# Two mixture-of-experts stages: from all experts on every row to rows scattered by expert

## The chip, the cores and the metric

The kernel runs on one core of one Trainium2 chip. The metric is device time in microseconds (us) of one execution; three executions of the kernel before took 1199.82, 1202.41 and 1206.64 us, median 1202.41 us. The core has a matmul engine (PE, with its weight load PEld), a vector engine (DVE), a scalar engine (ACT), a general engine (POOL) and a queue engine (SP); each takes its own instructions in order, and they meet only through semaphores. DMAs are started by the instruction streams of SP, ACT or POOL.

## The reference, cut to what matters

`x` is 8 batches of 512 rows of 128 channels, float32. Four residual layers follow each other, and the second and the fourth are the same mixture of experts with the same weights:

```python
x = x + rwkv(layernorm(x))
x = x + ffn(layernorm(x), router_w, w1, w2)
x = x + attention(layernorm(x))
x = x + ffn(layernorm(x), router_w, w1, w2)

def ffn(x, router_w, w1, w2):              # w1: 8 x 256 x 128, w2: 8 x 128 x 256
    tokens = x.reshape(-1, 128)            # 4096 rows
    topv, topi = top_k(tokens @ router_w.T, 2)
    w = softmax(topv)                      # gate: w at the two experts, 0 at the other six
    for e in range(8):
        h = gelu(tokens @ w1[e].T)
        out = out + gate[:, e:e + 1] * (h @ w2[e].T)
```

Only two of the eight gates of a row are not zero.

## The kernel before, in words

`program` (L2206) runs four stages one after the other in the same core: `rwkv_phase`, `moe_phase("moe0")`, `attention_stage`, `moe_phase("moe1")`. `x` stays in SBUF the whole time, row `t*128+p` of a batch on partition `p`. Each stage is one block with one hand-written instruction list per engine, and ends with a barrier of the engines. `load_rest` (L146) is what SP does during the first stage: it loads the rest of `x`, the expert weights and the attention weights.

`moe_phase` (L1713) works through 64 units `g` = (batch `b` of 8, expert `e` of 8). The batch stands transposed (channels on partitions, 512 rows along the free axis). To keep float32 accuracy with cheap one-pass matmuls, `x`, `w1`, half of `w2` and half of the hidden values are split into a rounded high part and a low rest (float32r). A unit is

- `up(g)` (L1874): for each half `k` of the 256 hidden values three float32r matmuls of 512 columns (L1885 to L1887);
- `gelu(g)` (L1970) on ACT: three activations of 128x512 (L1975, L1976, L1978);
- `low_hidden(g)` on DVE (L2130): the low rest of half of the hidden values;
- `down(g)` (L1889): one true float32 matmul of 512 columns, which the trace shows as two records (L1897), and three float32r ones (L1901 to L1903);
- `weigh(g)` and `accumulate(g)` on DVE (L2099, L2108): times the gate of each row, and summed over the experts.

Around this, a table `WHEN` places the preparation of later batches between the units: layer-norm statistics and scale (`Norm.statistics` L205 to L214, the power on POOL L230, `Norm.scale` L224), `turn` (four PE transposes, L1858), ACT's copies (L1955, L1958), `route` (L1866), the chain of small DVE operations that finds the two largest logits and their gates (`gates`, L2047 to L2084, one after the other through a semaphore), `fold` (L1871), and SP's trip of the gates through DRAM, which brings them to all partitions (L1833, L1839). `turn_out` (L1911) and `add` (L2113) transpose a batch's sum back and add it to `x`; in the last stage SP stores the batch (L1829). PE runs two units ahead of `down` with `up`, over double buffers in PSUM. `keep_busy` (L1916) multiplies without use in front of and behind the stage.

In the last part of the attention stage, `round_weights` (ACT, L1310) and `split_weights` (DVE, L1568) split the weights again for `moe1`, six pieces each.

## Time and profile before

| what | value |
|---|---|
| median of three runs | 1202.41 us (1199.82 to 1206.64) |
| profiled execution: its time, its span | 1206.71 us, 1205.0 us |
| PE busy, share of the span | 1078.1 us, 89% |
| DVE, ACT, POOL busy | 913.4, 656.2, 272.6 us |
| first transposes of `moe0`, of attention, of `moe1` | 289.93, 509.83, 986.92 us |
| mean granted TensorE clock | 0.951 of full speed |

A busy PE is a PE with at least one matmul in the pipe; the ends of matmuls are modelled, so the distance from start to start of neighbours in the timeline says more than their durations. Idle time of an engine that sets no end costs nothing.

### The profile page before, as it was taken

How to read it: one execution, taken by the hardware profiler on the slowest of the kernel's cores; microseconds unless marked ns; L12 is line 12 of the kernel's file. 1: busy time of each engine (PE TensorE's matmuls, PEld its weight loads, DVE VectorE, ACT ScalarE, POOL GpSimd, SP SyncE). 2: the span in 40 equal slices, each digit the busy share in tenths (PEclk: the TensorE clock that was granted, in tenths of full speed). 3: DMA queues.
4: the chain of work that ended last, by engine and by line, in shares of the span. 5: the costliest groups of instructions: out<-in, count | busy, mean ns of one | idle time of the engine just before them, and what ended most of it. 6: DMA issues, size and time to landing. Idle time of an engine off the chain costs nothing. (4 is left out here: it accounts for less than half of the span.)

```text
span 1205.0 us, 16367 instructions
## 1 busy us (share of the span) xinstructions
PE 1078.1 (89%) x5230; PEld 642.1 (53%) x5230; DVE 913.4 (76%) x1927; ACT 656.2 (54%) x1205; POOL 272.6 (23%) x300
## 2 busy tenths in 40 slices
PE   4889889978999999877789988999899989999998
PEld 1223333324666767534456555666556646667675
DVE  3778899995887777767777887778876738877776
ACT  1233444445655555487657675666755655555553
POOL 1455556551000000113112222222322220000000
PEclk9788899898999999989789998989999999999999
DMA  5000000000322322059778878678677203323320
GB/s 204 0 1 1 0 0 1 0 1 1 126 85 81 113 90 71 4 127 300 220 215 212 217 194 202 163 203 214 157 195 189 59 1 101 111 82 113 123 89 18
DMA packets 57487, 129.06 MB, mean 107 GB/s; under 512 B 9152, under 2 KB 11200, under 8 KB 56128
## 3 DMA queue, kind: packets, MB, share of 16 engines
q1 hardware_dynamic: 55360, 127.54, 38.2%
q8 instruction: 41, 0.67, 0.3%
q10 hardware_dynamic: 2048, 0.53, 0.2%
q14 instruction: 38, 0.31, 0.1%
HBM read 88.72 MB, written 36.70 MB: 104 GB/s over the span
## 5 line engine op out<-in xcount | busy, mean ns | idle before, releaser
L1554 DVE TENSOR_REDUCE attn_maxima<-attn_ps_p 128x1 f32<-128x512 f32 (+3 forms) x235 | 145.8, 636 | 60.1 <-PE attn_ps_p L1030 51.8
L1975 ACT ACTIVATE moe_hidden<-moe_ps_h 128x512 f32<-128x512 f32 x128 | 76.5, 598 | 144.3 <-PE moe_ps_y L1903 142.3
L1472 POOL TENSOR_SCALAR_AFFINE_SELECT attn_probs<-attn_probs 128x512 f32<-128x512 f32 x128 | 87.3, 718 | 292.2 <-ACT attn_probs L1283 292.2
L2099 DVE TENSOR_TENSOR moe_gated<-moe_ps_y,moe_gate_all 128x512 f32<-128x512 f32 x106 | 73.1, 689 | 72.0 <-issue 44.0
L1025 PE MATMUL attn_ps_p<-attn_stack 96*128 96x384 f32 (+3 forms) x341 | 118.0, 388 | 10.4 <-DVE attn_maxima L1554 10.3
L1073 PE MATMUL attn_ps_q<-attn_stack 128*128 128x128 f32 (+3 forms) x343 | 106.5, 374 | 6.1 <-DVE attn_maxima L1554 2.6
L609 POOL TENSOR_TENSOR rwkv_rs<-rwkv_recept,rwkv_state 128x512 f32<-128x512 f32 x64 | 76.0, 1187 | 106.7 <-DVE rwkv_state L691 106.7
L1554 DVE TENSOR_REDUCE attn_maxima<-attn_ps_t 128x1 f32<-128x384 f32 (+3 forms) x117 | 74.4, 636 | 30.2 <-PE attn_ps_t L1030 28.6
L691 DVE TENSOR_TENSOR_SCAN rwkv_state<-rwkv_decay,rwkv_kv 128x512 f32<-128x512 f32 x64 | 91.5, 1430 | 3.2
L2130 DVE TENSOR_TENSOR moe_hidden_low<-moe_hidden,moe_hidden_high 128x512 fp32r<-128x512 f32 x128 | 87.7, 685 | 6.8 <-ACT moe_hidden_high L1976 6.4
L1098 PE MATMUL attn_ps_o<-attn_probs,attn_v_ones 128*32 128x512 f32 (+3 forms) x1024 | 83.0, 443 | 0.6 <-POOL attn_probs L1472 0.6
L1025 PEld LDWEIGHTS attn_ps_p<-attn_stack 96*128 96x128 f32 x341 | 66.4, 207 | 21.5 <-DVE attn_maxima L1554 15.9
L1978 ACT ACTIVATE moe_hidden<-moe_ps_h 128x512 f32<-128x512 f32 x128 | 77.0, 601 | 0.2 <-PE moe_ps_h L1887 0.2
L2108 DVE TENSOR_TENSOR moe_total<-moe_total,moe_gated 128x512 f32<-128x512 f32 x112 | 76.4, 682 | 0.3
L1976 ACT ACTIVATE moe_hidden_high<-moe_ps_h 128x512 fp32r<-128x512 f32 x128 | 75.7, 591 | 0.0
L1073 PEld LDWEIGHTS attn_ps_q<-attn_stack 128*128 128x128 f32 x343 | 60.0, 198 | 27.6 <-issue 13.4
L230 POOL TENSOR_TENSOR attn_rstd<-attn_var_eps,minus_half 128x4 f32<-128x4 f32 x16 | 16.5, 1032 | 243.8 <-DVE attn_var_eps L214 243.8
L1278 ACT ACTIVATE attn_probs<-attn_ps_q 128x512 f32<-128x512 f32 x85 | 51.2, 602 | 33.6 <-PE attn_ps_q L1073 27.6
L358 PE MATMUL rwkv_ps_p<-rwkv_xf,mixing_in_w 128*128 128x512 f32 (+1 forms) x80 | 51.6, 731 | 17.4 <-POOL rwkv_xf L603 17.3
L1897 PE MATMUL moe_ps_y<-moe_hidden,value 128*128 128x512 f32 x128 | 65.4, 592 | 0.2 <-ACT moe_hidden L1978 0.2
L1897 PE MATMUL moe_ps_y<-moe_hidden,experts_in_w 128*128 128x512 f32 x128 | 65.4, 592 | 0.2 <-ACT moe_hidden L1978 0.2
L1025 PE MATMUL attn_ps_t<-attn_stack 96*128 96x512 f32 (+3 forms) x171 | 59.7, 381 | 6.1 <-DVE attn_maxima L1554 6.0
(280 smaller groups left out, 2592.0 us busy)
## 6 DMA issues: line engine op xcount, KB each, us to landing
moe_gate_all<-moe_gates SPq DMA_DIRECT2D x128, 256.0 KB, 5.1
attn_kept<-parts SPq DMA_DIRECT2D x32, 768.0 KB, 4.5
attn_stack<-attn_kept SPq DMA_DIRECT2D x128, 192.0 KB
attn_stack<-attn_kept SPq DMA_DIRECT2D x128, 96.0 KB
value<-attn_values SPq DMA_DIRECT2D x35, 256.0 KB, 4.1
attn_values<-attn_early SPq DMA_DIRECT2D x2, 1792.0 KB, 5.7
attn_values<-attn_probs SPq DMA_DIRECT2D x2, 1792.0 KB, 11.0
experts_in_w<-in_w SPq DMA_DIRECT2D x2, 1024.0 KB, 10.3
```

What stands on the lines that cost most here:

```text
L609: tt(rs[:, n, :], recept[:, s, :], state[:, n, 0:T], ALU.mult).then_inc(rs_ready, 1)
L691: nc.vector.tensor_tensor_scan(state[:, n, 1:T + 1], decay[:, s, :], kv[:, n % 2, :], 0.0, ALU.mult, ALU.add).then_inc(state_ready, 1)
L1025: return mm(tiles(m)[:, i, :], stack[0][q][0:ROWS, h + i, t * P:(t + 1) * P], stack[1][q][0:ROWS, h + i, 0:(t + 1) * P], **flags)
L1073: return mm(ps_h[n % 3][:, at:at + width], stack[1][q][:, h, j * P:(j + 1) * P], stack[0][q][:, h, j * P:T], start=True, stop=True)
L1098: last = mm(ps_o[32 * hh:32 * hh + 32, j * P:T], v_ones[:, b % 2, j, 4 * g + hh, :], probs[:, g % 2, hh, at:at + width], start=(g % 2 == 0 ...
L1472: nc.gpsimd.affine_select(out=tile, in_=tile, compare_op=ALU.is_ge, fill=0.0, base=0, pattern=[[0, 4], [1, P]], channel_multiplier=-1).the ...
L1554: nc.vector.tensor_reduce(maxima[:, u % 2, h:h + heads, t], tiles, AX_X, ALU.max).then_inc(g_free, 1)
L1897: mm(ps_y[s][:], w2_cols[:, second], hidden[:, s, T:], start=True, stop=False)
L1975: fn(hidden[:, s, 0:T], ps_h[s][0][:], ACT.Gelu)
L1978: fn(hidden[:, s, T:], ps_h[s][1][:], ACT.Gelu).then_inc(gelu_done, 1)
L2108: tt(total[:, b % 2, :], total[:, b % 2, :], gated[:, g % 3, :], ALU.add).then_inc(summed, 1)
L2130: tt(hidden_low[:, s, :], hidden[:, s, 0:T], hidden_high[:, s, :].bitcast(F32), ALU.subtract).then_inc(low_ready, 1)
```

## The change

Both expert stages are replaced. Each row now goes only through its two experts, in three parts one after the other.

Part A, per batch `c`: layer norm writes each normalized row twice, into `sent[c % 3]`, rows of 130 words (128 channels, an id, a gate). `turn`, `route` and a longer `gates` follow as before; then PE counts with small bf16 matmuls (`rank`) which place each row gets in the region of its expert, DVE turns that into row numbers (`give_places`), and POOL sends the rows with 8 indirect DMAs of 128 rows (`send`) into `buffer`, a DRAM tensor with a region of 4096 rows for each of the 8 experts. SP has filled that buffer with padding rows during the first stage (`prefill`, 2 x 17.1 MB). After the eighth batch DVE makes a table of 72 blocks of 128 slots (`make_table`): which expert, and where the block starts.

Part B, 36 units of two blocks: SP reads a block's start from the table into a register and loads the block; PE transposes it, multiplies in plain float32 with the `w1` columns at a register-chosen offset, ACT takes one gelu of 128x512, PE transposes the hidden values back, multiplies with `w2` at the same kind of offset, DVE weighs with the gate, and POOL sends each block's 128 results by an indirect DMA to `results` in DRAM.

Part C: SP fetches each batch's two result rows side by side, DVE adds them and adds the sum to `x`.

The weight splitting is gone from both places, and so are `keep_busy`, `fold`, the trip of the gates and `turn_out`. `clear_released` clears semaphores on SP in attention.

```diff
+    def prefill(self, sp, pad):                      # called at the end of load_rest
+        pad = pad.rearrange("p c -> (p c)").unsqueeze(0)
+        for phase, buffer in self.buffer.items():
+            rows_of, filled = buffer.rearrange("(n p) c -> n (p c)", p=P), self.prefilled[phase]
+            blocks = NE * REGION // P
+            sp.dma_start(rows_of[0:blocks], pad.broadcast_to([blocks, P * ROW])).then_inc(filled, 16)
...
         @block.sync
+            sp.wait_ge(table_ready, 2)
+            for s in range(3):
+                sp.wait_ge(scattered[s], sent_before[s] + all_sent[s])
+            for n in range(BLOCKS):
+                if n >= SLOTS:
+                    sp.wait_ge(returned[n % HELD], returned_before + 16 * ((n - SLOTS) // HELD + 1))
+                at = nc.sync.value_load(row_i[0:1, n:n + 1])
+                sp.dma_start(blocked[:, n % SLOTS, :], buffer[bass.ds(at, P), :]).then_inc(landed[n % SLOTS], 16)
+            for s in range(HELD):
+                sp.wait_ge(returned[s], returned_before + ALL_RETURNED)
+            for b in range(NB):
+                if b >= 2:
+                    sp.wait_ge(added, b - 1)
+                source = results[b * 2 * T:(b + 1) * 2 * T].rearrange("(t p k) c -> p t (k c)", p=P, k=2)
+                sp.dma_start(combined[:, b % 2], source).then_inc(fetched[b % 2], 16)
...
         @block.tensor
+            def up(i):
+                columns = [nc.tensor.value_load(column_i[0:1, n:n + 1]) for n in (2 * i, 2 * i + 1)]
+                pe.wait_ge(blockT_ready, i + 1)
+                if i >= 2:
+                    pe.wait_ge(gelu_done, i - 1)
+                for q in range(2):
+                    last = mm(ps_u[i % 2][:, q * HT:(q + 1) * HT], blockT[:, i % 2, q * P:(q + 1) * P],
+                              w1[:, bass.ds(columns[q], HT)], start=True, stop=True)
+            def down(i, columns):                    # four matmuls of 128 columns
+                        last = mm(ps_y[i % 2][:, q * C:(q + 1) * C], hiddenT[:, i % 2, n * P:(n + 1) * P],
+                                  w2[:, bass.ds(columns[q] + k * C, C)], start=(k == 0), stop=(k == HC - 1))
+            for c in range(NB):
+                if c + 1 < NB:
+                    turn(c + 1)
+                    route(c + 1)
+                rank(c)
+            pe.wait_ge(table_ready, 2)
+            for i in range(-3, UNITS):
+                if i + 3 < UNITS:
+                    turn_block(i + 3)                # two transposes
+                if 0 <= i + 2 < UNITS:
+                    columns[i + 2] = up(i + 2)
+                if 0 <= i + 1 < UNITS:
+                    turn_hidden(i + 1)               # four transposes
+                if i >= 0:
+                    down(i, columns.pop(i))
...
         @block.gpsimd
+            def send(c):
+                pool.wait_ge(indexed, c + 1)
+                for t in range(TC):
+                    for k in range(2):
+                        pool.indirect_dma_start(buffer, bass.IndirectOffsetOnAxis(ap=index[:, c % 3, k, t:t + 1], axis=0),
+                                                sent[c % 3][:, t, k, :], None).then_inc(scattered[c % 3], 16)
+            norm.on_pool(pool, 1)
+            norm.on_pool(pool, 2)
+            pool.wait_ge(prefilled[phase], 32)
+            for c in range(NB):
+                send(c)
+                if c + 3 < NB:
+                    norm.on_pool(pool, c + 3)
+            for i in range(UNITS):
+                give_back(i)                         # two indirect DMAs of 128 rows
...
         @block.vector
+            for c in range(NB):
+                if c + 1 < NB:
+                    scale(c + 1)                     # waits for scattered of batch c - 2
+                gates(c)
+                if c + 2 < NB:
+                    norm.statistics(v, c + 2)
+                give_places(c)
+            make_table()
+            for i in range(-1, UNITS):
+                if i + 1 < UNITS:
+                    take_hidden(i + 1)               # copy of 128x512 out of PSUM
+                if i >= 0:
+                    weigh(i)                         # 128x256; waits for returned of 8 blocks before
+            for b in range(NB):
+                add(b)
```

## Rows read from the trace of the kernel before

**Rows 1.** The page: the span, and each engine's busy time.
```profile
span 1205.0 us, 16367 instructions
PE 1078.1 (89%) x5230; PEld 642.1 (53%) x5230; DVE 913.4 (76%) x1927; ACT 656.2 (54%) x1205; POOL 272.6 (23%) x300
```

**Rows 2.** Stretches: start:end length, busy (count) by engine, PE clock, DMA share, GB/s.
```profile
0.00:290.00 290.00, 240.13 (x683) 82.89 (x684) 230.70 (x347) 108.83 (x171) 141.74 (x123) 0.90 0.06 22
290.00:510.00 220.00, 211.20 (x850) 148.21 (x851) 169.89 (x464) 117.74 (x236) 8.80 (x9) 0.99 0.24 78
987.00:1205.00 218.00, 206.66 (x842) 145.65 (x842) 164.00 (x442) 114.04 (x229) 7.05 (x7) 1.00 0.28 88
```

**Rows 3.** Timeline of PE inside one batch: start, length, instruction.
```profile
335.93 1.02 PE L1897 MATMUL moe_ps_y<-moe_hidden,experts_in_w 128*128 128x512 f32 x2
337.02 0.40 PE L1902 MATMUL moe_ps_y<-moe_hidden_high,moe_w_high 128*128 128x512 f32 x1
337.26 0.40 PE L1903 MATMUL moe_ps_y<-moe_hidden_low,moe_w_high 128*128 128x512 f32 x1
343.45 0.60 PE L1911 MATMUL moe_ps_t<-identity,moe_total 128*128 128x128 f32 x4
343.81 0.49 PE L1885 MATMUL moe_ps_h<-moe_x_high,moe_w_high 128*128 128x512 f32 x1
```

**Rows 4.** Groups by shape, 330 to 480 us: count, busy us and mean ns, idle before.
```profile
L2130 DVE TENSOR_TENSOR moe_hidden_low<-moe_hidden,moe_hidden_high 128x512 fp32r<-128x512 f32 x46 | 31.5, 684 | 2.0 <-ACT moe_hidden_high L1976 2.0
L1976 ACT ACTIVATE moe_hidden_high<-moe_ps_h 128x512 fp32r<-128x512 f32 x46 | 27.2, 590 | 0.0
```

**Rows 5.** Timeline of PE at the end of the first stage.
```profile
287.72 1.16 PE L436 MATMUL rwkv_ps_s<-mixing_in_w,rwkv_z 128*128 128x128 f32 x8 [0.82 <-DVE rwkv_z L674]
```

**Rows 6.** Timeline at the start of `moe1`, PE and DVE.
```profile
986.92 0.63 PE L1858 MATMUL moe_ps_t<-identity,soft 128*128 128x128 f32 x4 [1.04 <-PEq L771]
990.47 0.19 DVE L2047 COPY moe_logits<-moe_ps_r 128x32 f32<-128x32 f32 x1 [0.49 <-PE moe_ps_r L1866]
993.79 0.22 DVE L2084 TENSOR_TENSOR moe_gate<-moe_first,moe_second 128x32 f32<-128x32 f32 x1
994.50 0.87 DVE L205 BATCH_NORM_STATS2 attn_stats<-x_rows 128x6 f32<-128x128 f32 x4
996.03 0.16 DVE L214 TENSOR_TENSOR attn_var_eps<-attn_inner,attn_gap_square 128x4 f32<-128x4 f32 x1
997.33 1.12 DVE L224 TENSOR_SCALAR soft<-x_rows,attn_mean,attn_rstd 128x128 f32<-128x128 f32 x4 [1.13 <-POOL attn_rstd L230]
```

**Rows 7.** POOL's groups by shape, whole span.
```profile
L609 POOL TENSOR_TENSOR rwkv_rs<-rwkv_recept,rwkv_state 128x512 f32<-128x512 f32 x64 | 76.0, 1187 | 106.7 <-DVE rwkv_state L691 106.7
L230 POOL TENSOR_TENSOR moe_rstd<-moe_var_eps,minus_half 128x4 f32<-128x4 f32 x8 | 8.1, 1008 | 152.2 <-DVE moe_var_eps L214 152.2
```

**Rows 8.** SP's issue of DMAs, line L1839: ns min/median/max; its landing in us.
```profile
L1839 SPq DMA_DIRECT2D moe_gate_all<-moe_gates x128: 319/432/1124, 301.6 to 1163.9; - x128
DMA to landing us min/median/max: 3.0/5.1/7.0
```

**Rows 9.** PE's register instructions of the first stage's loop (L487), ns min/median/max.
```profile
L487 PEldq FUSED_REGOPS  x2: 68/68/68, 66.2 to 131.8; - x2
```

**Rows 10.** SP's own waits: total us, times, longest.
```profile
SPq L1839 <- DMA moe_gates<-moe_gate_rows: 18.0, 16, 2.9
```

**Rows 11.** DMAs: issues, KB each, median us to landing.
```profile
x_rows<-in_x SPq DMA_DIRECT2D x1, 512.0 KB, 3.6
moe_gates<-moe_gate_rows SPq DMA_DIRECT2D x16, 16.0 KB, 1.4
```

**Rows 12.** Timeline at the end of `moe0` and of the kernel.
```profile
508.56 0.69 DVE L2113 TENSOR_TENSOR x_rows<-x_rows,moe_ps_t 128x512 f32<-128x512 f32 x1 [0.75 <-PE moe_ps_t L1911]
509.83 0.63 PE L976 MATMUL attn_ps_t<-identity,attn_xn 128*128 128x128 f32 x4 [0.45 <-PEq L1747]
1201.85 0.69 DVE L2113 TENSOR_TENSOR x_rows<-x_rows,moe_ps_t 128x512 f32<-128x512 f32 x1 [0.75 <-PE moe_ps_t L1911]
```

More of the change, by code:

```diff
@@ L143, in _, with __init__, dram, load_rest @@
             pool.wait_ge(rows.started, 1)
-def load_rest(sp, aps, rows, experts, attention):
+class Dispatch:
+    def __init__(self, nc, ctx):
+        def dram(name, shape):
+            return nc.dram_tensor(name, shape, F32, kind="Internal").ap()
+        self.buffer = {phase: dram(f"{phase}_buffer", (NE * REGION + P, ROW)) for phase in ("moe0", "moe1")}
+        self.scattered = [ctx.enter_context(nc.semaphore(f"scattered{s}")) for s in range(3)]
+        self.returned = [ctx.enter_context(nc.semaphore(f"returned{s}")) for s in range(HELD)]
+        self.results = dram("expert_results", (2 * REGION, C))
+        self.prefilled = {phase: ctx.enter_context(nc.semaphore(f"{phase}_prefilled")) for phase in ("moe0", "moe1")}
+    def prefill(self, sp, pad):
[4 more added lines that the diff above has]
+            sp.dma_start(rows_of[0:blocks], pad.broadcast_to([blocks, P * ROW])).then_inc(filled, 16)
+            sp.dma_start(rows_of[blocks:blocks + 1], pad).then_inc(filled, 16)
+def load_rest(sp, aps, rows, experts, attention, dispatch):
     sel = aps["selections"]
@@ L150, in load_rest, with clear_released @@
     sp.dma_start(rows.codes[:], aps["codes"]).then_inc(rows.rest_loaded, 16)
-    experts.load(sp, aps["router"], aps["w1"], aps["w2"])
+    experts.load(sp, *(aps[n] for n in EXPERT_SHAPES))
     attention.load(sp, aps["attn_weights"], sel[:, 64 + P:64 + 2 * P], sel[:, 64 + 7 * P:64 + 8 * P], aps["lambda_raw"])
+    dispatch.prefill(sp, aps["pad"])
+def clear_released(nc, engine):
+    free = sorted(set(nc.released_uncleared_semaphores) & set(nc.free_semaphores))
+    starts = [n for n in free if n - 1 not in free]
+    ends = [n for n in free if n + 1 not in free]
+    for first, last in zip(starts, ends):
+        engine.sem_clear(range(first, last + 1))
 def wait_apart(engine, semaphore, value, passed):
@@ L1905, in turn_out @@
-            def turn_out(b):
-                pe.wait_ge(summed, (b + 1) * (NE - 1))
-                pe.wait_ge(x_low_ready, min(b + 3, NB - 1) + 1)
-                if b >= 1:
-                    pe.wait_ge(added, b)
-                for t in range(TC):
-                    last = nc.tensor.transpose(ps_t[:, t * P:(t + 1) * P], total[:, b % 2, t * P:(t + 1) * P], ident[:])
-                last.then_inc(out_turned, 1)
-            def keep_busy(out, times):
-                for _ in range(times):
-                    mm(out[:], ident[:], x[:, 0:T], start=True, stop=True)
+                if c >= 1:
+                    pe.wait_ge(placed, 2 * c)
@@ new lines, in gelu @@
+            def gelu(i):
+                act.wait_ge(up_done, i + 1)
+                if i >= 2:
+                    act.wait_ge(hidden_turned, i - 1)
+                fn(hidden[:, i % 2, :], ps_u[i % 2][:], ACT.Gelu).then_inc(gelu_done, 1)
+            nc.scalar.preload_act_table_set("gelu_and_others")
+            take_x(0)
+            for c in range(NB):
+                if c + 1 < NB:
+                    take_x(c + 1)
+                halve_gap(c)
+            for i in range(-3, UNITS - 2):
+                if i + 3 < UNITS:
+                    take_block(i + 3)
+                if i + 2 >= 0:
+                    gelu(i + 2)
@@ new lines, in add @@
+            def add(b):
+                v.wait_ge(fetched[b % 2], 16 * (b // 2 + 1))
+                rows_of = x[:, b * T:(b + 1) * T].rearrange("p (t c) -> p t c", t=TC)
+                one, two = (combined[:, b % 2, :, k * C:(k + 1) * C] for k in range(2))
+                tt(one, one, two, ALU.add).then_inc(paired, 1)
+                v.wait_ge(paired, b + 1)
+                tt(rows_of, rows_of, one, ALU.add).then_inc(added, 1)
+            norm.statistics(v, 1)
+            loads.wait(v)
```

662 lines of the change are left out of this document (266 added, 396 removed).

## The prediction, made before any run of the changed kernel

> **What bounds the kernel now.** I read the page's engine table first: PE is busy 1078 of 1205 us, so PE is the suspect [rows 1]. Then the stretches stage by stage: in both expert stages PE is busy 96% and 95% of the time at a granted clock of 0.99 and 1.00, DVE 77% and 75%, POOL next to nothing (8.8 and 7.1 us), DMA a quarter [rows 2]. So here PE is the bound, and DVE has room. The reader is to see in [rows 3] how densely it runs: one-pass matmuls of 512 columns follow each other at 0.24 us, and a float32 one takes 337.02 - 335.93 - 0.24 = 0.85 us. A unit of (batch, expert) has nine one-pass matmuls and one float32: 9 x 0.24 + 0.85 = 3.0 us, 64 units 192 us, and with transposes and routing the stage's 220 us. From the first transpose of `moe0` to that of attention it is 509.8 - 289.9 = 219.9 us, and `moe1` has 1205.0 - 986.9 = 218.1 us [rows 6, 12]. These two are what the change replaces. The rest (rwkv, attention) keeps its work.
>
> **The change, part by part.** Work on PE falls: 72 blocks instead of 4096 rows x 8 experts. But three parts that used to overlap now stand one behind the other, and new engines carry them.
>
> *The indirect DMA (POOL).* There are 64 sends and 72 returns a stage. The trace has no such operation. From below: SP needs 0.43 us to issue a plain DMA [rows 8], and POOL's smallest arithmetic, 512 elements, takes 1.01 us [rows 7]. From above: an issue that holds POOL until the packets land, 3.0 us, the least landing in [rows 8]. I take 1.2 us, near POOL's passes (1.01 and 1.19 us), because POOL must make 128 addresses in software; I keep 1.0 and 2.0 as likely ends, 3.0 as the far one.
>
> *Part A, routing.* Start: 990.47 - 986.92 = 3.6 us from the transposes to the logits, as before [rows 6]; but ahead of gates(0) DVE does statistics of batch 1 (996.19 - 994.50 = 1.7 us), waits 1.1 us for POOL's power and scales, so gates start at about 4.8. Scaling now writes each row twice: 4 x 128x256 instead of 4 x 128x128. The 1.12 us for four grow by 4 x 128 elements; DVE passes 512 elements in 0.68 us [rows 4], so about 0.55 us more, 1.7. Gates: 994.01 - 990.47 = 3.5 us. Statistics 1.7. Placing: five small dependent operations at the 0.22 us spacing of the gates, 1.1. The sum is 8.0 us a batch on DVE. The counting matmuls hide under the statistics. First batch placed at 4.8 + 3.5 + 1.7 + 1.1 = 11 us.
> POOL per batch: 8 x 1.2 = 9.6, and five times 1.0 for the power [rows 7]. This is more than DVE's 8.0, so POOL sets part A. The third scaling on waits for a batch's rows to have landed, some 2 us after the issue (1.4 us is the median for a small store [rows 11]); DVE's slack of 2.6 us covers nearly all of it, I add 2 us. A = 11 + 8 x 9.6 + 5 + 2 = 95 us. The table (a dozen small operations) hides under the last sends. Landing of the last: 2.
>
> *Part B, 36 units.* PE: two block transposes and four hidden ones at (343.81 - 343.45) / 4, about 0.11 us each [rows 3]: 0.66. `up`: two float32 matmuls of 256 columns, half of 0.85 each: 0.85. `down`: four of 128 columns; [rows 5] shows four of these (eight records) in 1.16 us including the last one's drain, about 0.24 each: 0.97. Together 2.5 us. At the clock of rwkv's stretch, 0.90, where PE is loaded but not packed [rows 2], 2.8.
> On top come two register loads a unit in PE's own stream, not shown in the trace. From below: 0.07 us, a register operation in the loop [rows 9], and nothing if the sequencer runs ahead. From above: a memory round trip, 18.0 / 16 = 1.1 us [rows 10], 2.2 a unit. I take 0.8 a unit, between, because PE's queue of issued matmuls can hide only part. Unit = 3.6 us, B = 130.
> Beside it: POOL 2 x 1.2 = 2.4; ACT a 256-wide copy and a 512-wide gelu, 0.35 + 0.6; DVE a 512-wide copy and a 256-wide product, 0.68 + 0.4 [rows 4]; SP 2 x (0.43 + a register load of up to 1.1) = 3.1 at worst. All below 3.6, so PE sets it. The buffer loop: a block's load waits for the return 16 blocks (8 units, 29 us) earlier. From load to return: landing 3, four units of pipeline 14, weigh 0.4, sends 2.4, landing 2: 22 us. It fits, but if a unit shrank to 2.6 us it would be 18 against 21, so this is late next.
> Filling before the first `down` is regular: register load and issue 1, landing 3, transposes, copy, `up`, gelu, transposes, copy 4: 8 us. Draining: weigh, two sends, landing: 5.
>
> *Part C, combining.* Eight fetches of 512 KB; a load of 512 KB lands in 3.6 us [rows 11]. Two buffers: each period is (3.6 + 0.43 + two DVE passes of 0.68 and a step, 1.5) / 2 = 2.8 us. 8 x 2.8 + 3.6 for the first = 26 us. Before, this work lay under the units; now nothing covers it. `moe1` adds the last store, 2.5 us (1205.0 - 1202.5 [rows 12]).
>
> *What costs nothing, and under what.* The prefill moves 2 x 17.1 MB on SP's queue while rwkv moves almost none (22 GB/s over 290 us, its loads [rows 2]). `moe0`'s half must land in the 290 us, which needs 60 GB/s; the loads of 0.5 MB in 3.6 us run at 146 GB/s. So rwkv hides it with 170 us to spare. The twelve splitting operations that attention loses lie on ACT and DVE at 0.59 and 0.68 us: at most 7 us, and mostly beside PE's work there; zero taken. Semaphore clearing: zero. The loss of `keep_busy` lets PE enter attention at the low clock: a few matmuls, inside the rounding.
>
> **Sum.** A 95 + 2, fill 8, B 130, drain 5, C 26: 266 us a stage. `moe0`: 266 - 220 = +46. `moe1`: 266 + 2.5 - 218 = +50.5. On the profiled execution's own 1206.7 us: 1303.2. The median of the runs is 4.3 us below that execution: 1299 us.
>
> On the register load the Trainium skill (DMA: Bandwidth & Descriptors, "Latency and other measured facts") gives a floor of about 600 ns for a `tensor_load`. By it two loads in a unit would cost 1.2 us fully exposed, a unit 4.0 us, each stage 14 us more; no row here shows it.
>
> **The rivals.**
> *Everything new is cheap: faster.* The place is PE's stream in part B and POOL's in part A. If an indirect DMA takes 1.0 us and register loads are run ahead of, at the full clock, then A = 11 + 64 + 5 + 2 = 82 (DVE's 8 x 8.0 + 11 gives 75, no more), B = 36 x 2.5 = 90, fill, landing, drain and combining 2 + 8 + 4.5 + 26: 212.5 us, -7.5 and -3: 1192 us by the median. It decides at a stage of 219 us: with the transfers at 1.0 a unit must be under 2.7 us. For it speaks that PE's work drops from 192 to 90 us and that the least POOL pass is 1.0; against it that everything must come out low at once. Chance 0.14.
> *POOL becomes the bound throughout.* At 2.0 us a transfer A = 11 + 128 + 5 + 2 = 146, B = 72 x 2 = 144, drain 7: 333 us, +113 and +117.5: 1433 us. It speaks for it that POOL is slow at everything in [rows 7] (1.19 us where DVE takes 0.68), against it that issuing 128 descriptors in SP's queue costs 0.43. It decides above 1.8 us in B and at 1.0 in A. Chance 0.17.
> The skill has a rule that would make this worse (SBUF — State Buffer, "SBUF: two separate sides"): transfers that POOL issues starve while DVE is in a two-port mode, 620 ns becoming about 3100. The large copies here leave PSUM, and DVE's 0.68 us for 512 elements [rows 4] is one element a cycle's pace, so I see only tiny candidates in part A; by the rule's ratio the 1.2 us would be 6 us where they meet.
> *PE stays at the low clock in part B.* Gaps at register loads keep PE from 2.4 GHz; in the rwkv stretch the grant averaged 0.90 with PE busy 83% [rows 2]. At 1.2 GHz a unit is 5.0 + 0.8 = 5.8 us, B 209, stage 345: +125 and +129.5, 1457 us. Chance 0.08.
> *The prefill isn't there in time,* so POOL waits ahead of the first send. Below 60 GB/s for the DRAM-to-DRAM copy; at 40, 17.1 MB take 428 us: about +130 on the forecast, 1430 us. Against it stand 146 GB/s in [rows 11]. Chance 0.03.
>
> **How the numbers follow.** The forecast, PE at 3.6 us a unit with POOL close behind, has 0.58. Its own range, with transfers from 1.0 to 1.6 us and units from 2.8 to 4.4: 1225 to 1375. The range given is 1190 to 1430: the faster rival's centre and the POOL rival's are its ends, so half of each (0.07 and 0.09) and most of the other two lie outside. A difference of 0.5% (6 us) is about what a measurement of this kernel can tell. Faster: 0.14, the rival. Same: 0.03, the narrow strip between. Slower: 0.58 + 0.17 + 0.08 + 0.03  = 0.86, less that strip: 0.83.
>
> **What would show it.** Right: part A about 95 us long with POOL full and PE almost idle; part B about 130 us with `down` starting every 3.6 us, PE's idle marked as issue ahead of `up`; some 26 us in which only SP and DVE work; rwkv and attention unchanged within 5 us. Wrong: `down` held by `returned` or `landed` (the buffer loop), POOL waiting for DVE in part A, a stage below 219 us, or a longer rwkv stage from the prefill's traffic.

## The result, and the profile after

The changed kernel takes 1312.64 us in the median of ten runs (1306.29 to 1321.7), the kernel before 1205.56 us (ten runs, 1198.17 to 1213.81). The ratio is 1.0888, 95% interval 1.0846 to 1.0930: the change makes the kernel almost 9% slower. The profiled execution took 1304.47 us. The page of the changed kernel begins so; it answers to [rows 1]:

```profile
span 1302.6 us, 17881 instructions
PE 927.5 (71%) x5108; PEld 562.3 (43%) x5108; DVE 789.0 (61%) x1787; ACT 506.3 (39%) x913; POOL 538.9 (41%) x578
```

Every engine but POOL has less to do than before, PE by 151 us, and the kernel is 98 us longer. So the work became smaller and the path longer. Where the time stands, by stretches (columns as in [rows 2]): the first stage, part A of `moe0` from its first send on, its part B, the end of the stage with combining in it, and attention.

```profile
0.00:289.00 289.00, 238.52 (x683) 80.60 (x684) 230.92 (x348) 108.83 (x171) 141.89 (x125) 0.90 0.44 140
299.60:385.60 86.00, 19.05 (x107) 16.04 (x107) 44.88 (x240) 4.95 (x13) 67.20 (x69) 0.50 0.15 49
399.50:527.00 127.50, 102.79 (x623) 82.42 (x620) 39.49 (x71) 32.04 (x66) 67.19 (x69) 1.00 0.24 65
527.00:563.00 36.00, 4.86 (x9) 2.31 (x10) 18.14 (x60) 1.97 (x3) 7.00 (x8) 0.55 0.50 135
557.40:1030.60 473.20, 420.06 (x2858) 265.10 (x2859) 345.37 (x670) 312.71 (x566) 115.23 (x163) 0.94 0.71 183
```

The first stage keeps its busy times while the prefill moves 140 GB/s beside it (22 before), and ends within 1 us of where it ended. Attention takes 473.2 us (477.1 before). In part A POOL is busy 67 of 86 us and PE stands at the lower clock (0.50); in part B PE is at full clock with 103 of 127.5 us busy, so neither PE nor POOL (67) fills it; at the end DVE works 18 of 36 us and nobody else much.

A table from the two profiles' timelines. Part A runs from the first transpose to the end of the last send, the fill from there to the first `down`, B to the end of the last `down`, the drain to the first fetch, C to the next stage's first transpose or to the end.

| us | A | fill | B | drain | C | stage | before |
|---|---|---|---|---|---|---|---|
| predicted | 95 | 10 | 130 | 5 | 26 | 266 | |
| `moe0` | 96.7 | 14.0 | 126.9 | 6.2 | 24.7 | 268.5 | 219.9 |
| `moe1` | 96.8 | 13.4 | 126.2 | 6.3 | 29.2 | 271.9 | 218.1 |

The two stages grew by 48.6 and 53.8 us, 102.4 together; attention gave 3.9 back and the first stage 1.0. That is the 97.6 us between the spans. The last two differences say little: in the thirteen traces that hold the changed kernel or a variant of it, where the code of these two stages is the same, the first stage ends between 284.0 and 294.6 us and attention takes 467.9 to 490.4 us.

What POOL does in part A, grouped (busy and mean ns, then idle before):

```profile
L1982 POOL DMA_INDIRECT moe_buffer<-sent,moe_index x64 | 62.0, 969 | 19.4 <-issue 19.4
L283 POOL TENSOR_TENSOR moe_rstd<-moe_var_eps,minus_half 128x4 f32<-128x4 f32 x5 | 5.2, 1044 | 0.1
```

An indirect DMA of 128 rows holds POOL for 0.97 us, and 0.30 us follow in which it waits for nothing that the profile shows: 19.4 / 64. So one costs 1.27 us, and 64 of them with five powers are 81.4 + 5.2 = 86.6 us: the part is POOL alone, from its first send (10.7 us after the stage's start) to its last.

Part B, PE's timeline over one unit:

```profile
449.91 1.13 PE L1892 MATMUL moe_ps_u<-experts_in_w,moe_blockT 128*128 x4 [0.85 <-ACT moe_blockT L1955]
450.88 0.60 PE L1902 MATMUL moe_ps_h<-identity,moe_hidden 128*128 128x128 f32 x4
451.31 1.33 PE L1912 MATMUL moe_ps_y<-experts_in_w,moe_hiddenT 128*128 x8
452.48 0.38 PE L1883 MATMUL moe_ps_x<-identity,moe_blocked 128*128 128x128 f32 x2
453.70 1.13 PE L1892 MATMUL moe_ps_u<-experts_in_w,moe_blockT 128*128 x4 [0.84 <-ACT moe_blockT L1955]
```

A unit takes 3.79 us here and 3.60 in the mean of 36. Ahead of these `up` PE idles 0.85 us; over part B it is 23.4 us in 32 waits. The releaser named is ACT's copy. But the copy ahead of the first of these `up` ended at 449.47 us (449.10 + 0.37), 0.44 us before it, and by the order of the program it holds the blocks of the unit after; PE's own wait instruction takes 0.05 us there. What came last is PE's own instruction stream. These are its instructions that are no matmuls, by line (ns min/median/max, then the forms): L1887 loads the registers, L1892 is `up`, L1912 `down`.

```profile
L1887 PEldq TENSOR_LOAD <-moe_column_i x144: 297/303/496, 392.2 to 1259.9; - x144
L1892 PEldq FUSED_REGOPS  x288: 37/94/165, 393.1 to 1261.1; - x144
L1892 PEldq SEQ_ASSERT  x144: 18/18/28, 393.3 to 1261.0; - x144
L1912 PEldq FUSED_REGOPS  x576: 37/74/177, 399.0 to 1266.4; - x192
L1912 PEldq SEQ_ASSERT  x288: 18/18/18, 399.2 to 1266.3; - x144
```

A unit has two loads (0.3 to 0.5 us each), and ahead of each of its six matmuls with a register address two register operations and a bound check. In this unit of the trace `up`'s second matmul is 0.40 us behind the first in the stream, and `down`'s four stand 0.36 to 0.42 us apart, where a float32 matmul of 128 columns (two records) needs 0.22 us of PE. From the first load of a unit to the end of what stands between the loads and the first matmul it is 0.82 to 0.97 us.

### The profile page after: what moved, and what is told of

Read it like the earlier page. It is cut to its first block and busy times, and to the rows that moved or that the text cites. A ratio compares the mean times of both kernels' runs of the same rounds, so it can differ in the third digit from the quotient of the medians.

```text
span 1302.6 us, 17881 instructions
## 1 busy us (share of the span) xinstructions
PE 927.5 (71%) x5108; PEld 562.3 (43%) x5108; DVE 789.0 (61%) x1787; ACT 506.3 (39%) x913; POOL 538.9 (41%) x578
## 5 line engine op out<-in xcount | busy, mean ns | idle before, releaser
L1989 POOL DMA_INDIRECT expert_results<-moe_weighed,moe_blocked x144 | 141.2, 980 | 149.5 <-DVE moe_weighed L2107 126.0
L2099 DVE COPY moe_hiddenT<-moe_ps_h 128x512 f32<-128x512 f32 x72 | 49.8, 692 | 192.0 <-PE moe_ps_h L1902 191.9
L1961 ACT ACTIVATE moe_hidden<-moe_ps_u 128x512 f32<-128x512 f32 x72 | 43.0, 597 | 108.4 <-PE moe_ps_u L1892 108.4
L1955 ACT COPY moe_blockT<-moe_ps_x 128x256 f32<-128x256 f32 x72 | 26.8, 372 | 136.3 <-PE moe_ps_x L1883 136.1
L1127 PEld LDWEIGHTS attn_ps_q<-attn_stack 128*128 128x128 f32 x343 | 59.6, 197 | 24.4 <-issue 13.5
L1982 POOL DMA_INDIRECT moe_buffer<-parts,moe_index x64 | 62.2, 972 | 19.3 <-issue 19.3
L1982 POOL DMA_INDIRECT moe_buffer<-sent,moe_index x64 | 62.0, 969 | 19.4 <-issue 19.4
L1883 PE MATMUL moe_ps_x<-identity,moe_blocked 128*128 128x128 f32 x144 | 30.2, 288 | 50.7 <-DMA moe_blocked<-moe_buffer 50.7
L411 PE MATMUL rwkv_ps_p<-rwkv_xf,mixing_in_w 128*128 128x512 f32 (+1 forms) x80 | 48.9, 696 | 18.6 <-POOL rwkv_xf L656 18.5
L1332 ACT ACTIVATE attn_probs<-attn_ps_q 128x512 f32<-128x512 f32 x85 | 51.2, 602 | 25.4 <-PE attn_ps_q L1127 24.4
L1892 PE MATMUL moe_ps_u<-experts_in_w,moe_blockT 128*128 x144 | 42.2, 417 | 25.0 <-ACT moe_blockT L1955 24.2
L1892 PE MATMUL moe_ps_u<-value,moe_blockT 128*128 x144 | 41.7, 413 | 24.3 <-ACT moe_blockT L1955 23.5
## 6 DMA issues: line engine op xcount, KB each, us to landing
moe_buffer<-in_pad SPq DMA_DIRECT2D x2, 16640.0 KB, 89.6
```

The lines of the kernel that those rows point to most:

```text
L1127: return mm(ps_h[n % 3][:, at:at + width], stack[1][q][:, h, j * P:(j + 1) * P], stack[0][q][:, h, j * P:T], start=True, stop=True)
L1332: fn(out[:, h, 0:4 * P], ps_h[n % 3], ACT.Exp, scale=SCALE).then_inc(exp_done, 1)
L1892: last = mm(ps_u[i % 2][:, q * HT:(q + 1) * HT], blockT[:, i % 2, q * P:(q + 1) * P], w1[:, bass.ds(columns[q], HT)], start=True, stop=True)
L1982: pool.indirect_dma_start(buffer, bass.IndirectOffsetOnAxis(ap=index[:, c % 3, k, t:t + 1], axis=0), sent[c % 3][:, t, k, :], None).then_i ...
L1989: pool.indirect_dma_start(results, bass.IndirectOffsetOnAxis(ap=to, axis=0), weighed[:, n % HELD, :], None, bounds_check=2 * REGION - 1, o ...
L2099: nc.vector.tensor_copy(hiddenT[:, i % 2, :], ps_h[i % 2][:]).then_inc(hiddenT_ready, 1)
```

## The experiments

Twelve kernels ran, each beside the kernel before on its chip, so two kernels of different groups are best compared by their ratios. "Unit" is the mean distance of two returns times two in `moe0`.

**Part B: what stands in PE's stream.** Four kernels stand beside the same runs of the kernel before (1208.82 us). First, constant experts (the blocks' positions stand in for their experts, so many blocks meet the wrong weights):

```diff
-                columns = [nc.tensor.value_load(column_i[0:1, n:n + 1]) for n in (2 * i, 2 * i + 1)]
+                columns = [n * NE // BLOCKS * HT for n in (2 * i, 2 * i + 1)]
```

> The expert of each block is a constant of the program (wrong experts for some blocks), so PE loads no register and computes no address. Theory S: in part B the instruction stream of PE is the bound, that is its two register loads and the address operations ahead of six matmuls; a unit falls from 3.54 us to 2.6 to 2.8, where POOL's two returns (2 x 1.29) or the matmuls take over, part B from 127 to about 97, the kernel by 55 to 65 us. Rival R, the buffer loop: SP waits 59 us in part B for returned results, and this sets the pace; then part B stays within 4 us of 127. Rival L, loads alone: the same as S here, it differs in the next run.

Measured: 1228.69 us, ratio 1.0203 (1.0129 to 1.0277); unit 2.58 us, part B 85.1, `moe0` 230.2 us. Everything that hangs on the registers costs 84 us of the whole, more than the 55 to 65 expected; 77 us of it lie in the two expert stages. PE's part B alone would be 2.36 us a unit (85.1 / 36) and ends ahead of the returns, so the drain behind it grows from 6.2 to 10.9 us. POOL's timeline shows what took over:

```profile
404.09 0.99 POOL L1989 DMA_INDIRECT expert_results<-moe_weighed,moe_blocked  x1 [0.30 <-issue]
405.39 0.98 POOL L1989 DMA_INDIRECT expert_results<-moe_weighed,moe_blocked  x1 [0.30 <-issue]
406.67 0.98 POOL L1989 DMA_INDIRECT expert_results<-moe_weighed,moe_blocked  x1 [0.30 <-issue]
```

Returns follow each other at 1.29 us; two are 2.58. This is the floor of part B and its drain together, and no run goes below it (each has 72 returns a stage). So a run at 2.58 says that PE's stream is shorter than that, not how much.

Second, the two loads kept and their values not used:

```diff
-                columns = [nc.tensor.value_load(column_i[0:1, n:n + 1]) for n in (2 * i, 2 * i + 1)]
+                for n in (2 * i, 2 * i + 1):
+                    nc.tensor.value_load(column_i[0:1, n:n + 1])
+                columns = [n * NE // BLOCKS * HT for n in (2 * i, 2 * i + 1)]
```

> PE still loads its two registers a unit, but the matmuls take constant addresses (wrong experts for some blocks). Theory S (loads and address arithmetic both): the loads alone cost 2 x 0.36 us of the stream, a unit is about 3.0 us, the kernel some 35 to 45 us faster than the changed one. Rival L (the loads alone are the gap): a unit stays at 3.5, the kernel within 6 us of the changed one. Rival R: unchanged too.

Measured: 1226.17 us, ratio 1.0162 (1.0094 to 1.0229), unit 2.58. It looks as if the loads were free. They weren't there: the program has 16441 instructions, as many as the one with constant experts, and its trace holds no register load of PE. Nobody used the values, so the compiler dropped the loads. This run is a repetition of the first and says nothing on the loads; I had first read it wrongly.

Third, one load in a unit, for both blocks:

```diff
+                columns = [nc.tensor.value_load(column_i[0:1, 2 * i:2 * i + 1])] * 2
```

> One register load a unit, used for both blocks (wrong expert where a unit's blocks differ); the address operations stay, for six matmuls. Theory S: one load is worth 0.36 us a unit, 13 us a stage, 26 us for the kernel. Rival L: one load is half of the whole 1.0 us gap, 0.5 us a unit, 36 us for the kernel. Rival R: nothing.

Measured: 1235.9 us, ratio 1.0224 (1.0146 to 1.0301), unit 2.58, part B 87.2. That is 77 us less than the changed kernel, where 26 or 36 were expected. The reason is in the trace: it has half the loads (72) but also half the register operations (144 and 288), with all bound checks, so the edit took away more than a load. Fourth, the computation unchanged, and the bounds of the value given where it is loaded:

```diff
+                columns = [nc.tensor.value_load(column_i[0:1, n:n + 1], min_val=0, max_val=(NE - 1) * HT)
+                           for n in (2 * i, 2 * i + 1)]
```

> The same work and the same result, but the two register loads are given their bounds (0 to 1792), so that the six bound checks a unit ahead of the matmuls can fall away or move to the load. Theory S: each check costs about 0.08 us with its spacing, six of them less two at the loads: 0.3 us a unit, 10 us a stage, about 20 us for the kernel. Rivals L and R: within 6 us of the changed kernel.

Measured: 1244.43 us, ratio 1.0301 (1.0233 to 1.0370); part B 90.0, unit 2.62, stages 232.8 and 237.0 us. All 144 loads are there; the checks stand behind them and are gone ahead of the matmuls, where few register operations are left:

```profile
L1887 PEldq TENSOR_LOAD <-moe_column_i x144: 294/300/489, 397.8 to 1208.4; - x144
L1887 PEldq FUSED_REGOPS  x144: 151/151/165, 398.3 to 1208.7; - x144
L1893 PEldq FUSED_REGOPS  x144: 42/47/47, 399.3 to 1209.3; - x144
L1913 PEldq ALU_OP  x144: 32/32/36, 404.9 to 1213.1; - x144
L1913 PEldq FUSED_REGOPS  x144: 46/51/51, 405.0 to 1213.2; - x144
```

PE's timeline has no gap ahead of `up` any more, and units follow at 2.5 to 2.6 us (rows of `turn_hidden` left out):

```profile
448.72 1.13 PE L1893 MATMUL moe_ps_u<-experts_in_w,moe_blockT 128*128 x4
450.12 1.06 PE L1913 MATMUL moe_ps_y<-experts_in_w,moe_hiddenT 128*128 x8
451.01 0.38 PE L1883 MATMUL moe_ps_x<-identity,moe_blocked 128*128 128x128 f32 x2
451.25 1.13 PE L1893 MATMUL moe_ps_u<-experts_in_w,moe_blockT 128*128 x4
```

So 68 us of the loss (71 by the ratios) are won back without touching the computation, where I had expected 20: I had priced a check at 0.08 us, and the register operations that go with it not at all. The buffer loop falls as a rival, too: SP's waits for returns lie off the path, since the loop runs at 2.6 us a unit with the same 16 buffers.

Two further kernels (before: 1206.36 us) split loads and arithmetic. In `load_once` the loads are made once ahead of part B for all units (wrong experts for most blocks):

```diff
+            once = [nc.tensor.value_load(column_i[0:1, n:n + 1]) for n in (0, BLOCKS // 2)]
...
+                              w1[:, bass.ds(once[q], HT)], start=True, stop=True)
```

> The changed kernel with PE's two register loads made once, ahead of part B, for all 36 units (so the experts are the wrong ones for most blocks); the address arithmetic and the bound checks of each of its six matmuls in a unit, which hang on these registers, stay where they are. In the trace of the changed kernel a unit of 3.76 us holds about 0.97 us from the first load's start to the end of what stands on the second (452.35 to 453.32). Theory T (PE's instruction stream is full, and loads and arithmetic simply add up in it): the unit falls by 0.8 to 1.0 us, to 2.65 to 2.8, part B to 93 to 100 us, the whole from 1312 to about 1250. Rival A (the arithmetic alone is the cost, as I read the three runs before, in one of which the loads turned out not to be in the program): the unit stays above 3.3. If the compiler also drops arithmetic that repeats itself, the unit reaches POOL's 2.58 and the run tells nothing; the trace's count of checks will show that.

Measured: 1231.3 us, ratio 1.0184 (1.0127 to 1.0241), unit 2.58. The third case of the expectation came: the compiler made repeated arithmetic once, and only the checks were left. It doesn't decide between loads and arithmetic; it does show that all the 432 checks (144 of `up` in the row below, 288 of `down`) by themselves fit under POOL's floor:

```profile
L1891 PEldq SEQ_ASSERT  x144: 18/18/28, 391.4 to 1184.8; - x144
L1891 PEldq FUSED_REGOPS  x8: 37/94/165, 391.2 to 1099.2; - x8
```

In `down_fixed` the loads and `up` stay as they are, and `down` reads a fixed expert's weights (wrong for many blocks):

```diff
-                                  w2[:, bass.ds(columns[q] + k * C, C)], start=(k == 0), stop=(k == HC - 1))
+                                  w2[:, bass.ds((2 * i + q) * NE // BLOCKS * HT + k * C, C)], ...
```

> The changed kernel with both register loads in each unit, used by the two matmuls of `up` alone; `down`, four matmuls of a unit, reads a fixed expert's weights (wrong for many blocks), so two thirds of the address arithmetic and checks are gone and the loads stay. Theory T (what counts is the total time of PE's instruction stream: 0.97 us around the loads, 0.8 of arithmetic in `up`, about 0.9 in `down`): 3.6 - 0.9 = 2.7 us or less, near POOL's floor of 2.58, part B 93 to 98 us, the whole about 1245. Rival L (a load holds the stream until what was issued is done, so it is never covered): PE's own work of about 2.4 plus 0.97 gives 3.3 us or more a unit, part B 119 or more.

Measured: 1241.49 us, ratio 1.0271 (1.0213 to 1.0328), unit 2.58, part B 87.4, with 144 loads. Rival L, in which a load is never covered, wanted 3.3 us and falls. Times of 2.58 hide how long the stream itself is, but the traces show it. From the first load of a unit to the first load of the next it is at least 3.57 us in the changed kernel, 2.48 in `bounded`, 2.31 in `one_load` and 2.01 in `down_fixed` (all units between 400 and 490 us). `down_fixed` leaves out four matmuls' arithmetic and is 3.6 - 2.0 = 1.6 us shorter, four times 0.40: the parts of the stream add up, loads and arithmetic alike. My expectation had the arithmetic of `down` at 0.9. So the loads, with up to 0.97 us around them in a unit, are hidden as long as the whole stream is shorter than POOL's 2.58 us, and exposed when it isn't: in the unit quoted above the 0.85 us ahead of `up` are these loads, in `down_fixed` the same loads cost nothing.

**Part A: is it POOL?** In `half_sends` only the row's first expert gets a copy, and combining fetches and adds only that (half of the results is left out):

```diff
-                    for k in range(2):
+                    for k in range(1):
                         pool.indirect_dma_start(buffer, bass.IndirectOffsetOnAxis(ap=index[:, c % 3, k, t:t + 1], axis=0),
```

> The changed kernel, but each token's row is sent to the first of its two experts only (32 sends of 128 rows a stage instead of 64), and combining fetches and adds only those; so half of the results are left out. Theory P (part A is set by the number of transfers that POOL issues, each 0.97 us and a gap of 0.30): the eight batches lose 4 x 1.27 = 5.1 us each of 11.1, DVE's 8 or so a batch becomes the bound, and part A falls from 96.7 to 75-80 us; with combining's fetches halved the whole goes down by 40 to 50 us, to about 1265. Rival D (part A is set by DVE's routing chain and the waits between engines, POOL only looks busy): part A stays above 92 us. Part B keeps its 72 blocks and its 127 us under both.

Measured: 1225.85 us (two runs), ratio 1.0210 (1.0104 to 1.0317); part A 63.3 us. POOL set the part: 32 sends less take away 33.4 us, which is nearly the 40.6 us that they cost. The rest is DVE, which now makes POOL wait (second row: its groups in part A of this kernel), with a batch at 6.8 us: (52.6 - 5.1) / 7 from the first to the last send, and at 7.2 us in the middle, where a batch has all its work. My 8.0 was too much, and so were the 75 to 80 us of part A and the 1265 us of the whole that followed from it.

```profile
L1982 POOL DMA_INDIRECT moe_buffer<-sent,moe_index x32 | 31.9, 997 | 10.8 <-issue 9.4 <-DVE moe_index L2063 1.4
L283 POOL TENSOR_TENSOR moe_rstd<-moe_var_eps,minus_half 128x4 f32<-128x4 f32 x6 | 6.2, 1034 | 11.5 <-DVE moe_var_eps L263 11.5
```

Its part B is as in the changed kernel, as both theories wanted: the granted clock is 1.00 and a unit takes 3.59 us.

```profile
363.00:489.00 126.00, 102.10 (x622) 82.19 (x620) 39.05 (x70) 32.01 (x66) 66.83 (x68) 1.00 0.19 49
```

**What else can be won.** The kernels here start from `bounded` (1244.43 us, ratio 1.0301). `b_four`, `b_order` and `b_warm` stand beside the same runs of the kernel before (1203.93 us). First, four buffers for combining's fetches:

```diff
-        combined = sb("combined", [P, 2, TC, 2 * C])
+        combined = sb("combined", [P, FETCHES, TC, 2 * C])        # FETCHES = 4, also in the waits
```

> The kernel with the bounds given at the register load, and four buffers for combining's fetches instead of two. Theory L (the 25 us of combining are latency: two fetches of 4.3 us in flight and two adding passes each): with four in flight combining falls to 8 passes of 1.6 us and one landing, about 17 us, and the whole from 1244 to 1228. Rival B (the fetches are bound by bandwidth: 8 x 0.5 MB in 25 us is 168 GB/s, and the loads of 0.5 MB in the kernel before ran at 146): combining stays at 23 to 25 us and the time within 4 us of 1244.

Measured: 1223.6 us, ratio 1.0177 (1.0071 to 1.0283). Combining falls from 24.4 to 18.7 us in `moe0` and from 28.2 to 20.6 in `moe1`, so it was latency, not bandwidth: the DMA rows give 4.1 us for a fetch with two in flight (`bounded`) and 4.9 with four. DVE now adds without a wait between batches, at 1.33 us each:

```profile
503.85 0.68 DVE L2116 TENSOR_TENSOR moe_combined<-moe_combined 128x512 f32<-128x512 f32 x1
504.57 0.69 DVE L2118 TENSOR_TENSOR x_rows<-x_rows,moe_combined 128x512 f32<-128x512 f32 x1
505.18 0.68 DVE L2116 TENSOR_TENSOR moe_combined<-moe_combined 128x512 f32<-128x512 f32 x1
```

Second, another order in part A: on DVE the gates and first places ahead of the next batch's scaling (below), on PE `rank` ahead of the next `turn`, on ACT the tanh of a batch ahead of the next copy.

```diff
+                gates(c)
+                if c == 0:
+                    give_places(c)
                 if c + 1 < NB:
                     scale(c + 1)
-                gates(c)
                 if c + 2 < NB:
                     norm.statistics(v, c + 2)
-                give_places(c)
+                if c > 0:
+                    give_places(c)
```

> The kernel with the bounds given at the register load, and part A's order changed: DVE makes the gates and, for the first batch, the places ahead of the next batch's scaling; PE counts a batch ahead of turning the next one; ACT makes the gap's tanh ahead of taking the next turned rows. Theory P (POOL sets part A once its first send has started): only the first send moves, from 10.7 us after the stage's start to about 8, part A goes from 96.7 to 94 us, and the whole from 1244 to about 1238. Rival D (DVE's chain sets each batch): the batch period of 11.1 us changes by more than 0.3 us. Third possibility: the order in which the third and later scalings wait for landed rows now holds up the gates, and part A gets longer.

Measured: 1245.17 us, ratio 1.0354 (1.0278 to 1.0430), no gain. The first send left 11.8 us after the start, later than the 10.7 before, and part A took 98.5 us for 96.7. POOL's timeline tells why; the places were ready at 296.8 us:

```profile
290.96 1.02 POOL L283 TENSOR_TENSOR moe_rstd<-moe_var_eps,minus_half 128x4 f32<-128x4 f32 x1 [1.53 <-DVE moe_var_eps L263]
299.76 1.01 POOL L283 TENSOR_TENSOR moe_rstd<-moe_var_eps,minus_half 128x4 f32<-128x4 f32 x1 [7.78 <-DVE moe_var_eps L263]
300.96 1.19 POOL L1983 DMA_INDIRECT moe_buffer<-sent,moe_index  x1 [0.19 <-issue]
```

The power of batch 2 stands in POOL's queue ahead of the first send, and its statistics now come after the places. DVE's order was mended without POOL's. `b_order2` (before: 1203.79) puts that power behind the send, and on DVE the places of every batch right behind its gates:

```diff
-            norm.on_pool(pool, 2)
...
                 send(c)
-                if c + 3 < NB:
-                    norm.on_pool(pool, c + 3)
+                if c + 2 < NB:
+                    norm.on_pool(pool, c + 2)
```

> The kernel with the bounds given at the register load, and part A's order changed as in the run before, with two things mended: POOL makes the power of batch c+2 behind send(c), where it made that of batch 2 ahead of the first send; and DVE makes the places of every batch right behind its gates. Theory Q (in b_order the first send stood in POOL's queue behind a power whose statistics DVE made later, so it left at 11.8 us in place of about 8): it now leaves 7.9 to 8.2 us after the stage's start; the batch period stays 8 x 1.27 + 1.05 = 11.1, with one power more among the sends, so part A is 8 + 81 + 6 = 95 us against 96.7, and the whole 1240 to 1244. Rival (the chain from a power to the places of that batch, 9.3 us by its operations, does not fit under one batch's 10.2 us of sends): POOL waits for the places and the batch period grows beyond 11.4.

Measured: 1239.13 us, ratio 1.0285 (1.0240 to 1.0330). The first send leaves 2.1 us earlier, at 8.6 us, but what follows takes 87.7 us for 86.0, 1.04 of it a sixth power among the sends, and part A is 96.3 us: `moe0` takes the same 232.8 us as `bounded`. Moving work of the engine that is the bound from ahead of its first item to behind it wins nothing.

Third, `b_warm` has matmuls that nobody reads, near the end of part A and, in the first expert stage, behind each addition of combining:

```diff
+            for _ in range(13):
+                mm(ps_y[0][:], ident[:], w1[:, 0:T], start=True, stop=True)
...
+                    for _ in range(3 if b < NB - 2 else 4):
+                        mm(ps_h[0][:], ident[:], w1[:, 0:T], start=True, stop=True)
```

> The kernel with the bounds given at the register load, and matmuls on PE whose output nothing reads: 13 of 512 columns near the end of part A, and 3 or 4 after each addition of combining in the first expert stage. Theory W (PE enters part B and attention at 1.2 GHz after its idle time and loses there what the slow matmuls add): fill falls from 13.4-14 to about 10 us a stage, and attention's first few matmuls, 1.09 us where later ones take 0.63, lose 0.4 us each, some 3 to 5 us in all; the whole from 1244 to 1232-1238. Rival N (both are covered by other waits, the fill by the landing of blocks and attention's start by its normalisation): within 3 us of 1244.

Measured: 1245.74 us, ratio 1.0374 (1.0302 to 1.0445), no gain. Fill and part B together take 104.2 us in `moe0` with and without it (106.0 and 104.7 in `moe1`). But PE was not kept at full clock up to the first `up`: the extra matmuls end at 390.4 us (377.23 + 13.14), and from 394.5 to 397.7 us the granted clock is 0.50 again: the first two `up` take 1.93 and 1.74 us, nearly as long as the 2.07 and 1.91 of `bounded`, where later ones take 1.13. So the run doesn't say what the fill would be at full clock.

```profile
377.23 13.14 PE L1929 MATMUL moe_ps_y<-experts_in_w,identity 128*128 128x512 f32 x26 [11.33 <-DMA moe_buffer<-sent,moe_index]
394.20 1.93 PE L1893 MATMUL moe_ps_u<-experts_in_w,moe_blockT 128*128 x4 [1.29 <-ACT moe_blockT L1965]
396.35 1.74 PE L1893 MATMUL moe_ps_u<-experts_in_w,moe_blockT 128*128 x4
```

In combining, PE's last queued matmul starts at 526.72, 4.6 us after the last addition (521.42 + 0.69), so attention starts at 528.19, 6.1 us behind that addition and not 0.5 as in `bounded`:

```profile
526.72 1.02 PE L1945 MATMUL moe_ps_h<-experts_in_w,identity 128*128 128x512 f32 x2
528.19 0.63 PE L1030 MATMUL attn_ps_t<-identity,attn_xn 128*128 128x128 f32 x4 [0.45 <-PEq L1746]
```

Attention's first transposes run in 0.63 us rather than the 1.09 of the changed kernel, which gives back 0.5 us of it.

Last, `pairs`: bounds at the load, four fetches, the mended order, powers made for two batches at once, and the first `up` ahead of the next transposes.

```diff
+                if c in (0, 1, 3):
+                    power_of_pair(pool, {0: 2, 1: 4, 3: 6}[c])   # 128x8 instead of twice 128x4
```

> What the runs pointed to, put together: bounds at the register load, four buffers in combining, part A in the mended order, and two new things: the powers of batches 2 to 7 are made for two batches at a time (three operations of POOL in part A instead of six), and the first three `up` are issued ahead of the next unit's transposes. First send at 8 us; part A 8 + 81 + 3 x 1.1 = 92 us (96.7); fill 12 to 12.5 us (14-15), since up(0) waited for the blocks of unit 1 (388.3 to 390.8 us in b_four's trace); B and drain as in b_four (89, 8), combining 19 and 21. A stage of 220 to 222 us for b_four's 227.7 and 229.4: the whole from 1223.6 to 1210 (1205 to 1216), which is within 1% of the kernel before and above it in the middle. Rival: POOL now waits for DVE, which makes statistics of two batches in one go, and part A stays above 95; the whole 1216 to 1222.

Measured: 1227.62 us, ratio 1.0211 (1.0167 to 1.0254); stages 227.0 and 226.6 us, part A 95.5 and 94.5. The expected 1210 us did not come. The first send of `moe0` left at 9.4 us and not at 8; a power of 128x8 takes 1.68 us, not the 1.1 I assumed, so three of them (5.0 us) cost as much as five of 128x4 (5.2); and the fill stayed at 14 to 16 us. Nothing shows it faster than `b_four`: the intervals of the two ratios overlap. No version that ran beats the kernel before; of those that compute the right result the best two stand at 1.018 and 1.021.

## Why the prediction was right, and where its reasons were not

The direction, the size (1299 us given, 1312.64 measured, 1% apart) and most parts came as forecast. For the profiled execution the sum said 1303.2 and it took 1304.47 us. The 4.3 us that I subtracted for the median went the wrong way: here the profiled execution was 8 us below the median, before it was 4 above. That the sum comes within 1.3 us of the profiled execution is luck: the two stages that the variants leave alone move by 10 and 22 us between traces, and some parts of the sum were off in opposite ways.

- **The indirect DMA, 1.2 us:** 1.27 (0.97 and a gap of 0.30). Near, and for the right reason: POOL full, PE at 1.2 GHz and almost idle, DVE waiting. Part A 95, measured 96.7: 10.7 us to the first send and 86.0 from there, so the 2 us added for waits on landed rows did not show.
- **DVE's 8.0 us a batch:** too much, 6.8 in `half_sends`; it was hidden anyway.
- **Fill, 8 + 2 us:** 14.0. Undersized. The loads of blocks come 0.81 us apart and the order on PE lets `up(0)` wait for the second unit's blocks. PE is also at the lower clock there: the first two `up` take 2.07 and 1.92 us, later ones 1.13. No run took this away: in `b_warm` they take 1.93 and 1.74, in `half_sends` 2.07 and 1.91. Putting the first `up` ahead of the next transposes, as `pairs` does, didn't shorten the fill. What sets it is open.
- **A unit, 3.6 us:** measured 3.60, with the wrong composition. I put 2.8 us of PE work (clock 0.90) and 0.8 of register loads. The clock was 1.00, the work is 2.36 (`static`), and what fills the unit is PE's instruction stream: two loads with 0.97 us around them *and* two register operations and a check ahead of each of six matmuls. I had priced the loads and left out the address arithmetic, though [rows 9] stood there with 68 ns each; in a unit there are twelve of its kind. That the sum agreed was two errors that cancel. The register load had a fair price: 0.3 to 0.5 us of PE each against my 0.4.
- **The "late next":** I named the buffer loop for a unit of 2.6 us. At 2.6 it did not bind; POOL's two returns at 2.58 did.
- **Drain 5, combining 26:** 6.2 and 24.7. In `moe0` the first fetch landed after 4.1 us for the 3.6 of [rows 11]; then come seven steps of 2.67 us ((555.57 - 536.87) / 7) and the last pair of additions, where I had counted eight steps of 2.8, so a landing too short and a step too many nearly cancel. `moe1`, with its stores among the fetches, took 29.2 against my 28.5 (26 and 2.5 for the last store).
- **Nothing for the prefill:** right, 89.6 us for 16640 KB, three times as fast as needed. Attention and the first stage: within 4 us and 1 us, less than they vary by themselves.

The rivals: "everything cheap" needed transfers at 1.0 and units under 2.7. The second half is within reach (`bounded`, 2.62), the first is not (1.27), and the shortest stage of any run took 226.6 us where it needed 219. "POOL throughout" has the right mechanism once the stream is short, with 1.29 us in place of 2.0. "PE at the low clock in B" is refuted by the clock of 1.00.

The floor of about 600 ns for a `tensor_load` that I quoted from the Trainium skill (DMA: Bandwidth & Descriptors, "Latency and other measured facts") doesn't fit this trace: 303 ns in the median of 144, 496 at most. The rule of the Trainium skill on transfers that starve beside DVE (SBUF — State Buffer, "SBUF: two separate sides") did not show in part A or B: the sends take 954 ns at least, 958 in the median and 1192 at most, the returns 975, 980 and 996. Whether any DVE operation of these parts is in the mode that the rule names, no run here shows.

So the 98 us go, by the runs, to these places: some 68 us to checks and arithmetic in PE's stream (`bounded`). The rest is argued from the parts, not taken away by a run: three parts stand behind one another, and POOL's 136 indirect DMAs a stage, 174 us, are the longest thing in them. PE's work fell by 151 us, where it no longer was the bound.

## What to carry to other kernels

Before giving a matmul a register address, count the instruction stream of the engine, not only its matmuls: small matmuls (0.22 us) are shorter than the address arithmetic and the bound check in front of them (0.40 us together with it). Give the bounds of a value where it is loaded; here that one argument was worth 5% of the kernel. And when dense work is exchanged for sparse, price the engine that moves the rows first: 136 transfers at 1.27 us are 80% of the 220 us that the dense stage took, before anything is computed.

## What the runs showed that I had not expected

- A gap of 0.30 us stands between one indirect DMA and the next on POOL, marked as waiting for nothing, in every kernel; a transfer lands 2.3 us after its issue.
- A register load whose value nobody uses disappears from the program, and repeated address arithmetic with it. An experiment that is to keep an instruction has to be read back from the trace.
- What the profile named as the end of PE's idle time (`<-ACT moe_blockT`) was the last semaphore and not the cause: PE's stream got there 0.44 us later.
- POOL's power of 128x8 takes 1.68 us and of 128x4 1.04: 0.16 us for each further column, so that pairing saves little.
